# A decoder block on eight cores: the mixer rewritten for one sequence at a time in fp32, and the attention units reordered

## Chip, cores and metric

The kernel runs on the 8 cores of one Trainium2 chip. Each core has its own two of the 16 sequences and all the weights, and the cores don't speak to each other. The time is that of the device, in microseconds, for the slowest core.

## The reference

Per sequence of 128 tokens and 256 channels, three layers follow, each with a residual and a norm:

```python
x = _layernorm(x + attn(x, ...))         # mixer, gated layer
x = _layernorm(x + xattn(x, ctx, ...))   # self and cross attention
x = _layernorm(x + ffn(x, ...))          # mixture of experts, low rank
```

```python
# attn
qkv = _rms(x) @ w_qkv.T
q, k, v = jnp.split(qkv, 3, axis=-1)
w = jnp.exp(_rms(k))
y = sigmoid(_rms(q)) * (cumsum(w * v) / (cumsum(w) + 1e-06))
u, g = jnp.split(y @ w_swiglu.T, 2, axis=-1)
return x + u * silu(g) @ w_out.T
# xattn
ln_out = _ln(x)
# q, qx (16 heads each), k, v (8 heads): ln_out is divided by a scale,
# clamped, rounded to 8 bits, and projected; q, qx and k get a norm per head
# kx, vx: projections of ctx, kx with a norm per head
cat = concat(gqa(q, k, v), gqa(qx, kx, vx))
return round8(cat / smooth) @ wproj * scale
```

## The kernel before, in words

Every engine's program is written out by hand, with semaphores between them. The order of the code is the order of the work on each engine. SP issues the loads: `CHUNKS` lists the weights in pieces of 128 x 1024 fp32, `RAW_RING` of them are held at a time, and a load waits until the piece in its slot has been used.

*Precision.* Where fp32 products are wanted from the faster fp32r type, a value is split: ScalarE writes the high part (`split_high`, L316), VectorE or GpSimd the remainder (`split_low`, L332 and L324), and `three` makes three products. This holds for the weights qkv, kx, vx, ug, out and for the activations x, ctx, y and the hidden rows (`keep_high` L379, `keep_low` L383, `hidt` L889 and L1125). The weights q, k, v are split too, but their left side is an 8-bit number, exact in one part, so two products do. The weights `proj` and those of the last layer are used whole, in fp32.

*Front.* Both sequences pass it together. x is scaled by its root mean square (L1084), turned and split; qkv (L647) follows; the squares (L857), one root for both on GpSimd (L1019), the exponentials (L872), `w_wv` (L1110), the running sums by a product with a triangle (L671), the denominator and y (L1114 to L1118). Between these stand the eight context projections (`cross`, L662), then their statistics and norm (`context_norm` on GpSimd, L512 and L513).

*Gated layer.* Eight steps; in each TensorE makes gate and value for both sequences (L688, 256 columns, three products per block), ScalarE silu (L895), VectorE the product (L1133), and after the split TensorE adds the output product (L700). Then residual, norm (`ln_statistics`, `ln_root`, `ln_apply`), turning ("in"), scaling by four variants (L910), and rounding to 8 bits with a clip, an exponent, a step and a sum (`steps_of`, `round_off`, L1150 to L1178). The four variants are done one after another, for both sequences at once.

*Projections.* `project` (L557) makes 4 heads of 128 for one sequence into one bank of PSUM, the accumulator memory. VectorE takes the statistics (L443), GpSimd the roots for both sequences together (`head_root`, L463 to L475), VectorE applies the norm for sequence 0 (L489) and ScalarE for sequence 1 (L500); TensorE turns the result (L355), and ScalarE keeps it with scale and shift (`keep_heads`, L532).

*Units.* A unit is 4 heads of one sequence; there are 16 of them, in `lagged`, phase by phase with the two sequences in turn. For unit n TensorE does: score n (L574), turn of the probabilities n-1, one projection for a phase two ahead, one or two turns, output projection of n-3 (`project_out`, L604), weighing of n-1 (L593). VectorE: row_max (L1205), the rounding of n-3 (L1228), scaling of n-2 (L1214), statistics, clip and exponent, reciprocal, step, norm of q for sequence 0 every other unit, `split_low`. ScalarE: keep_probs, exponent n (L940), keep_heads, the norm of sequence 1 every other unit, `split_high`. GpSimd: normalise (L1050), the sum for the rounding (L1056), and the roots. The projections go round a ring of three banks (`PROJ_RING`), so a projection waits for the norm of the one three before.

*Fillers.* `stay_busy` (L361) is a run of transposes with no use but to keep TensorE going; 18 and 8 of them stand in the front, 4, 4, 10 and 20 around the turn of "in".

The last layer (from `low` on) is the same in both kernels.

Of the kernel before, what the change touches and what calls it, by code (L numbers as in the profile page):

```python
# [16 lines left out]
F32 = mybir.dt.float32  # L17
F32R = mybir.dt.float32r
# [6 lines left out]
P = 128  # L25
# [3 lines left out]
D = 256  # L29
# [24 lines left out]
RAW_RING = 10  # L54
SPLIT_RING = 9

CHUNKS = ([("qkv", 0), ("qkv", 1), ("kx", 0), ("vx", 0), ("kx", 1), ("vx", 1), ("ug", 0), ("ug", 1), ("out", 0),
           ("ug", 2), ("ug", 3), ("out", 1), ("k", 0), ("q", 0), ("v", 0), ("k", 1), ("v", 1), ("q", 1), ("q", 2), ("q", 3)]
          + [c for a in range(4) for c in (("proj", a), ("q", a + 4))]
# [4 lines left out]
WHOLE = ("proj", "low", "w1", "b1", "a2", "w2")  # L64
SPLIT = [c for c in CHUNKS if c[0] not in WHOLE]
SPLIT_NUMBER = {c: n for n, c in enumerate(SPLIT)}

ON_VECTOR = {c for c in SPLIT if c[0] in FOLDED or c[0] in ("qkv", "vx") or c == ("ug", 0)}

LOW_AT = {c: sum((d in ON_VECTOR) == (c in ON_VECTOR) for d in SPLIT[:n + 1]) for n, c in enumerate(SPLIT)}  # L70
# [3 lines left out]
VARIANTS = {"k": 1, "q": 0, "v": 2, "qx": 3}  # L74
# [10 lines left out]
TURNS = [("x",), ("ctx",), ("y",), ("kx", 0, 0), ("kx", 0, 1), ("in",), ("kx", 1, 0), ("kx", 1, 1), ("k", 0, 0), ("q", 0, 0), ("k", 0, 1)]  # L85
for _n in range(UNITS + 1):
    if _n >= 1:
        TURNS.append(("p", _n - 1))
    if 1 <= _n <= SEQS:
        TURNS.append(("k", 1, _n - 1))  # L90
    if (_n + 1) // SEQS < PHASES:
        TURNS.append(("q", (_n + 1) // SEQS, (_n + 1) % SEQS))
TURNS += [("xt",), ("mask", 0), ("mask", 1), ("choice", 0), ("choice", 1)]
TURN = {e: n for n, e in enumerate(TURNS)}

PROJECTED = [(kind, c, t) for kind, c in ([("k", 0), ("q", 0), ("v", 0), ("k", 1), ("v", 1)] + [("q", a) for a in range(1, PHASES)])
             for t in range(SEQS)]
PROJ_RING = 3  # L100
PROJ_BANKS = [0, 1, 2, 3, 4, 5, 4, 5, 0, 1] + [(2 + j) % PROJ_RING for j in range(SEQS * (PHASES - 1))]

NORMS = [("k", 0), ("q", 0), ("k", 1)] + [("q", a) for a in range(1, PHASES)]
NORM = {c: n for n, c in enumerate(NORMS)}
QN_RING = 4
NORM_RING = 4
# [8 lines left out]
def three(left, right):  # L115

    return ((left[0], right[0]), (left[1], right[0]), (left[0], right[1]))


def build(nc, a, out):  # L120
    whole = ExitStack()
    with whole:
        def new(name, shape, dt=F32, stack=whole):
            return stack.enter_context(nc.sbuf_tensor(name, shape, dt))

        def pair(name, shape, stack=whole):
            return [new(name + h, shape, F32R, stack) for h in ("_high", "_low")]
# [4 lines left out]
        def sems(names):  # L132
# [4 lines left out]
        split = pair("split", [P, SPLIT_RING, WIDTH])  # L137
# [12 lines left out]
        ln_den = new("ln_den", [P, 2, SEQS])  # L150
        ln_rstd = new("ln_rstd", [P, 2, SEQS])
        head_stats = new("head_stats", [P, NORM_RING, SEQS, UNIT, 3])
        head_rstd = new("head_rstd", [P, 2, SEQS, UNIT])
        head_shift = new("head_shift", [P, 2, UNIT])
        kx_stats = new("kx_stats", [P, 2, SEQS, UNIT, 3])
        kx_rstd = new("kx_rstd", [P, 2, SEQS, UNIT])
# [4 lines left out]
        qn = new("qn", [P, QN_RING, UNIT, P])  # L161

# [3 lines left out]
        ctxt = pair("ctxt", [P, DC, T], mix)  # L166
        upto = new("upto", [P, P], stack=mix)
        squares = new("squares", [P, D], stack=mix)
        ss_x = new("ss_x", [P, SEQS], stack=mix)
        ss_qk = new("ss_qk", [P, SEQS, 2], stack=mix)  # L170
        xnt = pair("xnt", [P, DC, T], mix)
# [23 lines left out]
        att.close()

# [30 lines left out]
        p_gu = [region[:, k * BANK:(k + 1) * BANK] for k in range(2)]  # L227
# [1197 lines left out]
```

## Time and profile before

| | us |
|---|---|
| median of 2 runs (231.12 to 231.41) | 231.27 |
| the profiled execution | 231.28 |
| its span, slowest core | 229.5 |
| spans of the 8 cores | 226.5 to 229.5 |

Busy: TensorE 196.8 us, VectorE 156.6, ScalarE 125.2, GpSimd 108.7. A row of the timeline gives start, length, engine, line, what is written from what, and how many instructions are merged; in brackets the idle time before it and what ended it. Two starts in a row give the true cost, as the shown lengths overlap at their ends. An fp32 matmul leaves two records, an fp32r matmul and a transpose one.

### The profile page before, as it was taken

Reading aid. Unit: us, or ns where it says so; the run is one execution under the profiler, and the core shown is the slowest. Engines: PE = TensorE matmul, PEld = TensorE weight load, DVE = VectorE, ACT = ScalarE, POOL = GpSimd, SP = SyncE. Lnnn points to the kernel's source line nnn. Section 1 sums busy time; section 2 is a strip of 40 time slices with the busy share of each in tenths; the row PEclk is TensorE's granted clock in tenths of the full one; section 3 lists DMA queues with packets and bytes.
Section 4 is the critical chain, followed back from the end, with each engine's and each line's share of the span. In section 5 each row is a group of like instructions: output and inputs, shape, how many; then the busy total and the mean of one; then the engine's idle time right before and its main releaser. Section 6 shows DMA issues by size and latency. Waiting matters only on the chain.

```text
span 229.5 us, 3417 instructions; the slowest of 8 cores (226.5 to 229.5 us)
## 1 busy us (share of the span) xinstructions
PE 196.8 (86%) x1099; PEld 167.5 (73%) x1099; DVE 156.6 (68%) x360; ACT 125.2 (55%) x328; POOL 108.7 (47%) x125
## 2 busy tenths in 40 slices
PE   6695999794978986989999999999987989899990
PEld 6583588694866766877888888888876877678770
DVE  0764395999499798789999996867448547412154
ACT  4666378688693849895947475757430025131200
POOL 3065456699708584646666666485440000212121
PEclk9798599999799996799999999999999999999998
DMA  6999927966120220200133123312000000000001
GB/s 159 296 318 343 340 85 194 254 201 199 73 85 9 91 69 24 91 1 3 57 130 98 41 60 126 126 59 91 0 4 0 3 0 0 0 0 0 0 3 46
DMA packets 6208, 21.09 MB, mean 92 GB/s; under 512 B 688, under 2 KB 816, under 8 KB 6192
## 3 DMA queue, kind: packets, MB, share of 16 engines
q1 hardware_dynamic: 6192, 20.89, 28.8%
q8 instruction: 9, 0.15, 0.3%
q14 instruction: 7, 0.06, 0.1%
HBM read 20.62 MB, written 0.26 MB: 91 GB/s over the span
## 4 chain that ended last, share of the span: by engine, by line
PE 28%; POOL 21%; issue 19%; DVE 16%; ACT 8%; DMA 4%; SPq 1%; POOLq 0%; DVEq 0%; ACTq 0%
POOL fsum L1056 7%; POOL head_rstd L464 5%; DMA raw<-in_kx 4%; POOL probs L1050 4%; PE region L769 4%; PE p_last L604 2%; PE region L662 2%; PE region L700 2%; PE region L805 2%; DVE split_low L332 2%; PE turn L355 2%; DVE hidt_low L1125 2%; PE region L688 2%; DVE head_stats L443 2%; ACT probs L940 2%
## 5 line engine op out<-in xcount | busy, mean ns | idle before, releaser
L604 PE MATMUL p_last<-raw,catq 128*128 128x256 f32 x128 | 31.2, 386 | 4.6 <-DVE catq L1228 4.6
L1050 POOL TENSOR_TENSOR probs<-probs,precip 128x512 f32<-128x512 f32 x16 | 17.2, 1077 | 32.8 <-DVE precip L1209 32.8
L604 PEld LDWEIGHTS p_last<-raw,catq 128*128 128x128 f32 x128 | 23.1, 190 | 9.3 <-DVE catq L1228 6.8
L324 POOL TENSOR_TENSOR split_low<-raw,split_high 128x1024 fp32r<-128x1024 f32 x7 | 17.8, 2557 | 17.7 <-ACT split_high L316 17.7
L940 ACT ACTIVATE probs<-cum,negmax 128x128 f32<-128x128 f32 x64 | 22.6, 374 | 5.5 <-DVE negmax L1205 4.1
L332 DVE SCALAR_TENSOR_TENSOR split_low<-raw,fold,split_high 128x512 fp32r<-128x512 f32 x24 | 24.3, 1052 | 0.0
L947 ACT ACTIVATE pt<-turn 128x512 f32<-128x512 f32 x16 | 9.6, 602 | 25.2 <-PE turn L355 25.1
L361 PE MATMUL cum<-ident 128*128 128x128 f32 x127 | 18.6, 303 | 2.0 <-POOL upto L1014 2.0
L1073 POOL TENSOR_TENSOR part<-act,weight 128x256 f32<-128x256 f32 x8 | 6.0, 753 | 29.7 <-ACT act L991 18.7
L1205 DVE TENSOR_REDUCE negmax<-cum 128x4 f32<-128x512 f32 x16 | 11.0, 687 | 12.4 <-PE cum L574 12.4
L361 PEld LDWEIGHTS cum<-ident 128*128 128x128 f32 x127 | 17.1, 160 | 2.4 <-POOL upto L1014 2.0
L557 PE MATMUL region<-split_high,xq 128*128 128x512 f32 x38 | 16.9, 444 | 2.2 <-DVE xq L1178 2.2
L464 POOL TENSOR_TENSOR head_rstd<-head_rstd,half_neg 128x8 f32<-128x8 f32 x10 | 17.1, 1712 | 0.8
L1056 POOL TENSOR_TENSOR fsum<-fy,fstep 128x512 f32<-128x512 bf16 x14 | 17.4, 1246 | 0.0
L316 ACT ACTIVATE split_high<-raw,fold 128x512 fp32r<-128x512 f32 x24 | 16.0, 730 | 0.0
L557 PE MATMUL region<-split_low,xq 128*128 128x512 f32 x38 | 15.5, 407 | 0.0
L316 ACT ACTIVATE split_high<-raw 128x1024 fp32r<-128x1024 f32 (+1 forms) x12 | 12.2, 1026 | 4.4 <-DMA raw<-in_qkv 2.0
L985 ACT ACTIVATE act<-region,vec 128x256 f32<-128x256 f32 x8 | 3.8, 474 | 18.4 <-PE region L805 17.3
L940 ACT ACTIVATION_READ_ACCUMULATOR probs<-cum,negmax 128x1 f32 x64 | 13.8, 215 | 0.0
L443 DVE BATCH_NORM_STATS2 head_stats<-region 128x6 f32<-128x256 f32 x34 | 12.6, 417 | 1.6 <-PE region L557 1.6
L1342 DVE TENSOR_TENSOR mixed<-act,cum 128x256 f32<-128x256 f32 x8 | 3.4, 420 | 14.8 <-PE cum L813 14.3
L489 DVE TENSOR_SCALAR qn<-region,head_stats,head_rstd 128x128 f32<-128x128 f32 x36 | 12.3, 403 | 1.7 <-POOL head_shift L475 1.5
(222 smaller groups left out, 540.2 us busy)
## 6 DMA issues: line engine op xcount, KB each, us to landing
raw<-in_q SPq DMA_DIRECT2D x8, 512.0 KB, 6.5
raw<-in_proj SPq DMA_DIRECT2D x8, 512.0 KB, 4.5
raw<-in_ug SPq DMA_DIRECT2D x4, 512.0 KB, 14.0
raw<-in_w SPq DMA_DIRECT2D x4, 512.0 KB, 4.3
raw<-in_kx SPq DMA_DIRECT2D x2, 512.0 KB, 8.7
raw<-in_vx SPq DMA_DIRECT2D x2, 512.0 KB, 9.9
raw<-in_out SPq DMA_DIRECT2D x2, 512.0 KB, 15.3
raw<-in_k SPq DMA_DIRECT2D x2, 512.0 KB, 13.0
```

Source lines behind the costliest of these rows:

```text
L316: last = act.activation(split[0][:, s % SPLIT_RING, cols], raw[:, n % RAW_RING, cols], ACT.Identity, scale=scale)
L324: pool.tensor_tensor(split[1][:, s % SPLIT_RING, cols], raw[:, n % RAW_RING, cols], split[0][:, s % SPLIT_RING, cols].bitcast(F32), ALU.su ...
L332: last = dve.scalar_tensor_tensor(split[1][:, s % SPLIT_RING, cols], raw[:, n % RAW_RING, cols], scale, split[0][:, s % SPLIT_RING, cols]. ...
L361: pe.transpose(cum[:, 0, 0:P], ident[:], ident[:])
L443: last = dve.bn_stats(stats[:, h:h + 2, :].rearrange("p h s -> p (h s)"), heads[:, h:h + 2, :].rearrange("p h d -> p d h"))
L464: return pool.tensor_tensor(rstd, rstd, half_neg[:], ALU.pow)
L489: last = dve.tensor_scalar(qn[:, item % QN_RING, h, :], heads[:, h, :], head_stats[:, n % NORM_RING, 0, h, 1:2], head_rstd[:, n % 2, 0, h: ...
L557: mm = pe.matmul(bank_of_item(kind, c, t), left, right, start=k == 0, stop=k == len(parts) - 1)
L604: mm = pe.matmul(p_out[:, t, :], catq[:, n % 4, h, :], whole_weights("proj", a, slice(h * D, (h + 1) * D)), start=n == 0 and h == 0, stop= ...
L940: last = act.activation(probs[:, n % 2, h, :], p_score[:, h, :], ACT.Exp, bias=negmax[:, n % 2, h:h + 1], accum_out=psums[:, n % 2, h:h + 1])
L1050: pool.tensor_tensor(probs[:, n % 2], probs[:, n % 2], precip[:, n % 2, :].unsqueeze(2).to_broadcast([P, UNIT, P]), ALU.mult).then_inc(p_n ...
L1056: pool.tensor_tensor(csum[:, n % 2], cy[:, n % 2], cstep[:, n % 2], ALU.add).then_inc(cat_sum, 1)
```

## The change

- Only the weights q, k, v are still split, always on VectorE. `three`, `keep_high`, `keep_low` and the splits of hidden rows are gone: qkv, kx, vx, ug and out are used whole, in fp32. `RAW_RING` is 13 instead of 10, `SPLIT_RING` 8 instead of 9.
- x is turned as it comes; the root mean square enters afterwards, in the means of k and q and in the weighing of v. Squares, roots, exponentials, running sums and y are done for each sequence by itself. Only one context projection (kx, 0, 0) stands ahead of the gated layer.
- The gated layer has 16 steps of one sequence: steps 0 to 7 are sequence 0, 8 to 15 sequence 1. Inside it stand another context projection, both of their norms (now like the heads' norm), the splits, the norm of sequence 0, its turn (step 11), its scaling by pairs of variants (`scale_in`, steps 11 and 12), its rounding (steps 13 and 14) and the projections of k, q and v for sequence 0 (steps 14 and 15). The fillers there are gone.
- `ORDER` puts the units of sequence 0 two phases ahead of those of sequence 1. Tables say in which unit each projection, norm and turn stands; there are 24 projections inside the units, six of them of the context in fp32. Norms are applied on ScalarE for q of sequence 1 and two others, on VectorE for the rest; roots are taken per item. Sequence 1 is turned, scaled and rounded in units 0 and 1.

```diff
-RAW_RING = 10
-SPLIT_RING = 9
+RAW_RING = 13
+SPLIT_RING = 8
...
+LEAD = 2
+ORDER = ([(a, 0) for a in range(LEAD)] + [(a, t) for b in range(PHASES - LEAD) for a, t in ((b + LEAD, 0), (b, 1))]
+         + [(a, 1) for a in range(PHASES - LEAD, PHASES)])
...
+PROJECT = {0: [("vx", 0, 0), ("v", 1, 0)], 1: [("k", 0, 1), ("q", 0, 1), ("q", 3, 0)], 2: [("v", 0, 1), ("q", 1, 1)],
...
+APPLY = {0: [("q", 1, 0), ("k", 1, 0)], 1: [("q", 2, 0)], 2: [("k", 0, 1), ("q", 0, 1), ("q", 3, 0)], 3: [("q", 1, 1)],
...
+PROJ_RING = 3
+PROJ_BANKS, _at = [5, 5, 3, 4, 5, 0, 1, 2], 0
+for _item in PROJECTED[len(EARLY):]:
+    if _item == ("vx", 0, 0):
+        PROJ_BANKS.append(5)
+    else:
+        PROJ_BANKS.append(_at % PROJ_RING)
+        _at += 1
```

The gated layer on TensorE, and the waits of a projection for its bank:

```python
for g in range(STEPS + 2):
    t, k = divmod(g, FC)
    ...
    if g == 11:
        turn_in(0)
    if g == 14:
        project(pe, ("k", 0, 0))
        project(pe, ("q", 0, 0))
    if g == 15:
        project(pe, ("v", 0, 0))
    if g < STEPS:
        wait(pe, hid_done, g - 1)
...
def wait_bank(pe, j):
    before = [i for i in range(j) if PROJ_BANKS[i] == PROJ_BANKS[j]]
    if before:
        item = PROJECTED[before[-1]]
        if item in KEPT_V:
            pe.wait_ge(v_kept, KEPT_V.index(item) + 1)
        else:
            wait_normed(pe, item)
```

VectorE and ScalarE at those steps and in a unit:

```python
# VectorE, gated layer, behind the product of step g
if g in low_at:
    split_low(dve, SPLIT[low_at[g]])
if g == 13:
    steps_of(0, 0)
    round_off(0, 0)
if g == 14:
    steps_of(0, 1)
    head_statistics(dve, ("k", 0, 0))
    head_statistics(dve, ("q", 0, 0))
    round_off(0, 1)
# VectorE, unit n
row_max(n)
if within(n - 3):
    cat_round(n - 3)
if n == 1:
    round_off(1, 1)
if within(n - 2):
    cat_scale(n - 2)
for item in APPLY[n] if 1 <= n < 14 else ():
    ...
```

**Order on TensorE, steps 13 to 15 of the gated layer.** After the change (region is the bank of gate and value or of the output, cum and p_last are banks that the projections borrow, xq are the rounded rows):

```order
L671 MATMUL region<-yt,raw 128x128 x4
L682 MATMUL region<-raw,hid 128x256
L535 MATMUL cum<-split_high,xq 128x512
L535 MATMUL cum<-split_low,xq 128x512
L535 MATMUL cum<-split_high,xq 128x512
L535 MATMUL cum<-split_low,xq 128x512
...
L671 MATMUL region<-yt,raw 128x128 x4
L682 MATMUL region<-raw,hid 128x256
L535 MATMUL p_last<-split_high,xq 128x512
L535 MATMUL p_last<-split_low,xq 128x512
```

The projections of sequence 0 now stand between the gated steps of sequence 1, and these wait behind them; before, all projections stood behind the last gated step.

**Order on TensorE, unit 6.** Before (kt and qt are turned keys and queries, pt the turned probabilities, catq the rounded result):

```order
L574 MATMUL cum<-kt_self,qt 128x128 x4
L355 MATMUL turn<-ident,probs 128x128 x4
L557 MATMUL region<-split_high,xq 128x512
L557 MATMUL region<-split_low,xq 128x512
L557 MATMUL region<-split_high,xq 128x512
L557 MATMUL region<-split_low,xq 128x512
L355 MATMUL turn<-ident,qn 128x128 x4
L604 MATMUL p_last<-raw,catq 128x256 x4
L593 MATMUL cum<-pt,v_self 128x256 x2
```

and after the change:

```order
L552 MATMUL cum<-kt_cross,qt 128x128 x4
L352 MATMUL turn<-ident,probs 128x128 x4
L535 MATMUL region<-split_high,xq 128x512
L535 MATMUL region<-split_low,xq 128x512
L535 MATMUL region<-split_high,xq 128x512
L535 MATMUL region<-split_low,xq 128x512
L535 MATMUL region<-raw,ctxt 128x512 x2
L352 MATMUL turn<-ident,qn 128x128 x4
L579 MATMUL p_last<-raw,catq 128x256 x4
L568 MATMUL cum<-pt,v_self 128x256 x2
```

A second projection, of the context, has come in ahead of the output projection; the rest of the unit is as it was.

**Order on ScalarE, unit 0.** Before (probs are the exponentials, qn a normed head, fy the scaled rows):

```order
L940 ACTIVATE probs,psums<-cum,negmax 128x128 x4
L532 ACTIVATE qt<-turn,vec 128x512
L500 ACTIVATE qn<-p_last,head_shift,head_rstd 128x128 x4
L316 ACTIVATE split_high<-raw,fold 128x512 x2
L947 ACTIVATE pt<-turn 128x512
```

and after the change:

```order
L847 ACTIVATE fy<-turn,in_shift,in_gain 128x128 x4
L880 ACTIVATE probs,psums<-cum,negmax 128x128 x4
L847 ACTIVATE fy<-turn,in_shift,in_gain 128x128 x4
L478 ACTIVATE qn<-region,head_shift,head_rstd 128x128 x4
L497 ACTIVATE qt<-turn,vec 128x512
L503 ACTIVATE v_cross<-p_last 128x512
L503 ACTIVATE v_self<-region 128x512
L321 ACTIVATE split_high<-raw,fold 128x512 x2
L887 ACTIVATE pt<-turn 128x512
```

Two scalings of sequence 1 and two keeps have come into the unit, all of them ahead of the split and of the probabilities of unit 0.

## Rows read from the trace of the kernel before

**Rows 1.** The page's first part: busy us, share of the span, instructions.

```profile
PE 196.8 (86%) x1099; PEld 167.5 (73%) x1099; DVE 156.6 (68%) x360; ACT 125.2 (55%) x328; POOL 108.7 (47%) x125
```

**Rows 2.** The chain of waits, 10 to 60 us: start, length, what.

```profile
15.43 0.47 ACT squares L857 x2
...
23.12 3.75 PE cum L671 x4
```

**Rows 3.** TensorE's timeline: start, length, line, count, idle time and releaser.

```profile
2.00 3.81 PE L361 MATMUL cum<-ident 128*128 128x128 f32 x18 [2.00 <-POOL upto L1014]
...
10.73 0.77 PE L647 MATMUL region<-split_high,xnt_high 128*128 128x512 f32 x1
...
35.51 0.39 PE L688 MATMUL region<-xnt_high,split_high 128*128 128x256 f32 x1
...
53.38 0.28 PE L700 MATMUL region<-split_low,hidt_high 128*128 128x256 f32 x1
56.74 0.55 PE L700 MATMUL region<-split_high,hidt_high 128*128 128x256 f32 x1 [3.08 <-DVE hidt_low L1125]
...
82.58 1.05 PE L574 MATMUL cum<-kt_self,qt 128*128 128x128 f32 x8
```

**Rows 4.** TensorE's timeline in the units.

```profile
123.50 1.05 PE L574 MATMUL cum<-kt_self,qt 128*128 128x128 f32 x8
124.39 0.60 PE L355 MATMUL turn<-ident,probs 128*128 128x128 f32 x4
124.75 0.48 PE L557 MATMUL region<-split_high,xq 128*128 128x512 f32 x1
...
125.77 0.60 PE L355 MATMUL turn<-ident,qn 128*128 128x128 f32 x4
126.20 1.89 PE L604 MATMUL p_last<-raw,catq 128*128 128x256 f32 x8
...
128.79 1.05 PE L574 MATMUL cum<-kt_cross,qt 128*128 128x128 f32 x8
...
166.25 1.05 PE L574 MATMUL cum<-kt_cross,qt 128*128 128x128 f32 x8
```

**Rows 5.** VectorE's timeline in the front and the units.

```profile
27.64 3.35 DVE L1116 RECIPROCAL den<-den 128x512 f32<-128x512 f32 x1
...
47.92 1.41 DVE L332 SCALAR_TENSOR_TENSOR split_low<-raw,fold,split_high 128x512 fp32r<-128x512 f32 x2
...
85.10 0.67 DVE L1205 TENSOR_REDUCE negmax<-cum 128x4 f32<-128x512 f32 x1
...
96.38 0.69 DVE L1205 TENSOR_REDUCE negmax<-cum 128x4 f32<-128x512 f32 x1 [0.75 <-PE cum L574]
...
119.48 0.68 DVE L1205 TENSOR_REDUCE negmax<-cum 128x4 f32<-128x512 f32 x1
...
121.28 0.74 DVE L443 BATCH_NORM_STATS2 head_stats<-region 128x6 f32<-128x256 f32 x2
...
122.79 1.36 DVE L489 TENSOR_SCALAR qn<-region,head_stats,head_rstd 128x128 f32<-128x128 f32 x4
```

**Rows 6.** ScalarE's timeline in the gated layer and in a unit.

```profile
49.30 1.32 ACT L316 ACTIVATE split_high<-raw,fold 128x512 fp32r<-128x512 f32 x2
...
120.19 0.37 ACT L940 ACTIVATE probs<-cum,negmax 128x128 f32<-128x128 f32 x1 [0.74 <-PE turn L355]
...
121.57 0.79 ACT L532 ACTIVATE qt<-turn,vec 128x512 f32<-128x512 f32 x1
122.23 1.52 ACT L500 ACTIVATE qn<-region,head_shift,head_rstd 128x128 f32<-128x128 f32 x4
```

**Rows 7.** Windows: stretch, length, busy PE, PEld, DVE, ACT, POOL; clock, DMA, GB/s.

```profile
23.00:29.00 6.00, 5.88 (x10) 3.37 (x11) 2.36 (x3) 2.04 (x3) 2.35 (x1) 0.50 0.98 339
57.00:59.50 2.50, 2.50 (x13) 2.50 (x13) 0.78 (x1) 1.65 (x3) 2.42 (x3) 0.50 0.59 197
60.00:67.00 7.00, 5.99 (x53) 5.51 (x51) 5.67 (x17) 5.73 (x10) 1.81 (x2) 1.00 0.02 3
```

More of the change, by code:

```diff
@@ L136, in build @@
         raw = new("raw", [P, RAW_RING, WIDTH])
-        split = pair("split", [P, SPLIT_RING, WIDTH])
+        split = [new("split" + h, [P, SPLIT_RING, WIDTH], F32R) for h in ("_high", "_low")]
         resid = new("resid", [P, SEQS, D])
@@ L317, in split_high, with split_low @@
                 last.then_inc(high_done, 1)
[L319 to L327 removed]
+        def split_low(dve, *chunks):
             for c in chunks:
@@ new lines, in heads_of, with of_engine, wait_normed, head_statistics @@
+        def heads_of(item):
+            return bank_of_item(item).rearrange("p (h d) -> p h d", h=UNIT)
+        def of_engine(item):
+            return sum((other in ON_SCALAR) == (item in ON_SCALAR) for other in NORMS[:NORM[item] + 1])
+        def wait_normed(eng, item):
+            eng.wait_ge(normed[item in ON_SCALAR], of_engine(item))
+        def head_statistics(dve, item):
+            n = NORM[item] % NORM_RING
+            dve.wait_ge(projected, PROJECTED.index(item) + 1)
+            heads = heads_of(item)
+            for h in range(0, UNIT, 2):
+                last = dve.bn_stats(head_stats[:, n, h:h + 2, :].rearrange("p h s -> p (h s)"),
+                                    heads[:, h:h + 2, :].rearrange("p h d -> p d h"))
+            last.then_inc(stat_done, 1)
@@ L526, in keep_heads, with turn_heads @@
+            last.then_inc(normed[True], 1)
+        def turn_heads(pe, item):
+            wait_normed(pe, item)
+            turns(pe, item, [qn[:, NORM[item] % QN_RING, h, :] for h in range(UNIT)])
+        def keep_heads(act, item):
+            kind, c, t = item
+            wait_turned(act, item)
             if kind == "q":
-                wait(act, scored, SEQS * (c - 3) + t + 1)
-                to, ln = qt[:, c % 3, t], 0 if c < PHASES // 2 else 2
+                n = ORDER.index((c, t))
+                wait(act, scored, n - QT_RING + 1)
+                to, ln = qt[:, n % QT_RING], 0 if c < PHASES // 2 else 2
@@ new lines, in project @@
+        def project(pe, item):
+            kind, c, t = item
+            j = PROJECTED.index(item)
+            need(pe, kind, c)
+            wait_bank(pe, j)
+            if kind in ("kx", "vx"):
+                wait_taken(pe, ("ctx",))
+                parts = [(ctxt[:, d, t * P:(t + 1) * P], whole_weights(kind, c, slice(d * BANK, (d + 1) * BANK))) for d in range(DC)]
+            else:
+                variant = VARIANTS["qx" if kind == "q" and c >= PHASES // 2 else kind]
+                pe.wait_ge(xq_ready, 2 * t + variant // 2 + 1)
+                parts = [(xq[:, t, variant, d, :], w) for d in range(DC) for w in weights(kind, c, slice(d * BANK, (d + 1) * BANK))]
@@ L676, in _ @@
[L676 to L683 removed]
+                    pe.wait_ge(weighed, t + 1)
+                    pe.matmul(cum[:, t, :], upto[:], w_wv[:, t].rearrange("p m d -> p (m d)"), start=True, stop=True).then_inc(cum_done, 1)
+                project(pe, ("kx", 0, 0))
```

935 lines of the change are left out of this document (427 added, 508 removed), and 3 rows, old and new, of the table PROJECT.

## The prediction

> **What bounds the kernel now.** I read four views. The page's first part [rows 1] makes TensorE (PE) the fullest engine, but that is an average over stages. The chain of waits [rows 2] shows the first stage: the squares of the mixer begin at 15.43 and only at 23.12 the running sums, since both sequences pass every step together. TensorE's timeline [rows 3] gives the borders: mixer projections 10.73, first product of the gated layer 35.51, score of unit 0 at 82.58. The timelines of the units [rows 4, 5] show score 0.89 (123.50 to 124.39), a turn of four blocks 0.36 to 0.43, a projection 1.02, then the output projection and weighing 2.59 together (126.20 to 128.79). The score of the last unit starts at 166.25 [rows 4], so 15 units take 83.7 us, 5.6 each; such a dense unit has 5.3 of TensorE work. The loop is therefore bound by TensorE, which does its instructions strictly in their order, with VectorE close behind [rows 1]. What follows the last unit is the same code in both kernels.
>
> Times run on the profiled execution's clock: 231.28 us for a span of 229.5, and the median of the runs is 231.27, so a difference in the span is added to 231.3.
>
> **Term A, up to the first gated product: 35.5 becomes 20.6.** x is turned while it is still raw, and no high or low part is formed. The filler transposes start at 2.00 and take 0.21 each at 1.2 GHz (18 in 3.81, [rows 3]); 12, the four turns and 6 more end at 6.6, where qkv can begin instead of at 10.73. An output projection of four fp32 products of 256 columns takes 1.73 (the 2.59 less 0.86 for weighing, which has half its columns), so 0.43 each; qkv has 12 such blocks, 5.2 us at 2.4 GHz. The clock is the unknown: the running sums at 23 to 29 us ran wholly at 1.2 GHz [rows 7]. At 1.2 until about 10 us it costs 1.7 more; the ends are 0.7 and 3.1. Sequence 0 is projected at 12.2. Squares to sums took 7.7 for both sequences [rows 2]; for one, with the squares of the other between, I take 3.2: sums at 15.4, done at 16.3. VectorE copies the context first, until 17.0; denominator 0.4, reciprocal 1.7 (half of 3.35 for 512 columns, [rows 5]), quotient 0.5, turning and copying 1.0: 20.6. The other seven context projections no longer stand here, and the transfers are no longer awaited. **-14.9.**
>
> **Term B, from there to the score of unit 0: 47.1 becomes 52.1.** Pure TensorE work: 16 steps of gated products (eight records of 128 columns like a score, 0.89) and one output product (0.43), 21.1; four turns 1.7, kx 1.75 (two fp32 products of 512 columns, 4 x 0.43), k, q, v of sequence 0 3.0, and behind the last step 4.7 of projections and turns: 31.5. The waits come from order. Step 5: the turn of kx stands behind VectorE's apply of 1.36, 2.0. Step 10: the same, and a fold, 1.3. Step 11: the turn of the normed rows waits for statistics, root and apply, 2.6. Step 14: between that turn and the first quantised pair ScalarE has silu, a split of 1.32 [rows 6], four scalings, silu, four scalings, silu (four operations of 128 columns take 1.4, [rows 6]), and VectorE then 2.4 of quantising: 8.6 us, of which TensorE fills 4.0, wait 4.6. Step 15: v waits for the second pair, and VectorE does behind the hidden product of step 14 a split-low of 1.4 (47.92, [rows 5]), three steps, two statistics and the rounding, together 4.3 and the latency; wait 4.5. Queued behind v are the gated products 15 and with them the end of sequence 1. At these two waits no filler stands. Before, a wait of 3.08 brought 1.2 GHz for the next 2.5 us and more [rows 3, 7], while the fillers at 60 to 67 us kept 2.4 [rows 7]: I add 3.3 for the clock and 2.3 for small waits at the end. Score of unit 0: 20.6 + 31.5 + 20.6 = 72.7 against 82.6. **+5.0**; without the clock +1.7, with all waits at pure work -15.6.
>
> **Term C, score of unit 0 to score of unit 15: 83.7 becomes 116.8.** 24 projections stand in the units instead of 12, six of them fp32 of 1.75. TensorE's work in units 0 to 14 is 4.5, 5.9, 4.9, 6.3, 6.3, 7.4, 7.1, 7.1, 7.4, 7.1, 5.7, 5.3, 5.3, 5.1, 5.1 (3.5 for score, output and weighing, 0.4 for the turn of the probabilities, 1.0 or 1.75 a projection, 0.4 a turn; the last two are as long as before): 90.4, +6.7 alone.
>
> To this come two kinds of wait. First, ScalarE in unit 0: scaling, exponentials (1.38, [rows 6]), scaling, norm of k 1.4, keep 0.7, two keeps of 0.5, split 1.3: 10.0. VectorE's split-low of q 3 waits for it and ends at 11.4 after the score; row_max of unit 1 stands behind it, and behind that a rounding and the norm of (q, 1, 0), 13.9. TensorE had reached (q, 0, 1), which needs that bank, at 8.1. It waits 5.9, falls to 1.2 GHz, and unit 2 begins at 20 instead of 10.4: +9.6. In the kernel before, two units from row_max to row_max took 11.3 (85.10 to 96.38, [rows 5]).
>
> Second, the ring of three banks. With two projections a unit the second finds its bank taken by an item of the unit before, whose norm stands in the present unit behind row_max. On VectorE: score end to row_max 0.2, row_max, cat_round and cat_scale 1.8, norm 1.36 (122.79, [rows 5]): 4.3 after the score's start, where TensorE is there at 2.3. On ScalarE: row_max, exponentials, norm 1.4 to 1.5: 4.65. So the wait is 1.9 or 2.3, in units 4 to 9, and 3.0 for both at unit 2. Units 5 to 9 become 10.1, 9.1, 9.5, 9.5, 9.5; units 2 to 4 become 8.0, 6.3, 8.3. Added: 11.6 in units 5 to 9, 5.1 in 2 to 4. 90.4 + 9.6 + 16.7 = 116.7. The new work of VectorE (five more statistics, three more norms, quantising of sequence 1, about 14 us) lies in these longer units: 8.5 in the fullest against 9.1. The splits and roots taken from GpSimd (POOL) cost nothing here. **+33.1.**
>
> **Sum.** -14.9 + 5.0 + 33.1 = +23.2: 231.3 + 23.2 = 254.5. I say 254. The tail gives nothing: its weights are asked for by unit 10 and are in long before.
>
> At one price a rule speaks against the change. Rows: a projection of four fp32r products of 512 columns takes 1.02 and an fp32 product of 256 columns 0.43, 3.4 times as much per column [rows 4]. The Trainium skill, FP8 and Floating Point Precision, section TensorE Precision Notes, has true FP32 as four passes through the array; that would be 0.51 a block. For the 92 blocks that are new in fp32 it would be up to 7 us more, 262 in place of 254.5. I keep the row.
>
> **The rivals.**
> 1. The ring waits are covered. For it: a turn and an output projection follow a wait, and VectorE may be earlier than I have it. Against: the norm cannot start before row_max of its own unit, and that needs the score. Then C is 90.4 + 9.6 = 100.0 (+16.3): 237.7.
> 2. ScalarE and VectorE run ahead, on the other side. The place is steps 11 to 15 and the ring: if their orders are early enough, the 14.8 of waits there (2.6, 4.6, 4.5 and most of the clock's 3.3) go as well: 222.9, and at pure work everywhere about 207. It decides from the point at which under half of my 47 us of waits are real (break-even is 23). For it: TensorE's timeline before has few waits of over 1 us. Against: the orders are fixed in the program, and before only one projection stood in a unit.
> 3. The clock. The 2 us waits of every unit bring 1.2 GHz, as 3.08 did [rows 3, 7]. Three to four us of work at half rate cost 1.5 to 2 in each of units 5 to 9: 262.
> 4. The front does not come earlier, because qkv runs cold to its end (3.1 for 1.7) and the small roots add 1: 257, inside the forecast's own range.
>
> **How the numbers follow.** Forecast (with 4) 0.70, own range 243 to 261; rival 1 0.14; rival 2 0.07; rival 3 0.09. A difference of 2% (4.6 us) is about what a measurement of this kernel can tell. Slower by over 2% (above 235.9) holds the forecast, rival 3 and most of rival 1: 0.84. Faster (below 226.6) is rival 2 with a little: 0.08. Between: 0.08, from the low end of rival 1 and the high end of 2. For 8 in 10 the range goes down to rival 1 and up to rival 3: 236 to 263.
>
> **What would show it.** Right: first gated product at 19 to 22; TensorE idle for over 3 us before L535 at steps 14 and 15, released by VectorE's xq; score of unit 0 at 70 to 76; row_max of unit 1 about 10 us behind that of unit 0, its split_low released by ScalarE; units 5 to 9 of 9 to 10 us with an idle of about 2 before L535, released by qn of VectorE or ScalarE; units 13 to 15 of 5.1. Wrong: a unit 0 score before 62, or units 5 to 9 of 7.5 or less. Then the time is under 240.

## The result, and the profile after

The changed kernel takes 261.28 us, median of 11 runs (260.31 to 263.94); the kernel before, run beside it, 231.02 (10 runs, 229.63 to 231.67). The ratio is 1.1325, 95% interval 1.129 to 1.1361: slower, by 30 us where 23 were forecast. The profiled execution took 261.99 with a span of 260.2.

| | forecast | measured |
|---|---|---|
| first gated product | 20.6 | 20.33 |
| score of unit 0 | 72.7 | 72.76 |
| from there to the score of unit 15 | 116.8 | 124.2 |
| from there to the end | 63.2 | 63.2 |

The page's first part, of the kernel after (against [rows 1]):

```profile
PE 208.9 (80%) x1053; PEld 165.0 (63%) x1053; DVE 141.0 (54%) x390; ACT 112.3 (43%) x321; POOL 81.4 (31%) x114
```

TensorE has 46 records fewer (x1053 for x1099) and is busy 12 us longer (208.9 for 196.8): an fp32 product leaves two records where three fp32r products left three, but a block of 256 columns takes 0.43 where the three took 0.35 (12.89 to 13.24 before), and more stretches run at a lower clock.

TensorE's timeline of the front, the gated layer and the borders of the units, after, on core 2, the slowest (against [rows 3]):

```profile
6.79 6.18 PE L622 MATMUL region<-raw,xrt 128*128 128x512 f32 x16 [0.42 <-DMA raw<-in_qkv]
15.01 2.44 PE L632 MATMUL cum<-w_wv,upto 128*128 128x512 f32 x4 [0.46 <-DVE w_wv L1041]
20.33 2.39 PE L671 MATMUL region<-yt,raw 128*128 128x128 f32 x16 [0.52 <-issue]
...
29.22 0.75 PE L352 MATMUL turn<-ident,qn 128*128 128x128 f32 x4 [1.44 <-DVE qn L467]
44.27 0.44 PE L352 MATMUL turn<-ident,xn 128*128 128x128 f32 x2 [2.06 <-DVE xn L1102]
53.03 0.47 PE L535 MATMUL cum<-split_high,xq 128*128 128x512 f32 x1 [4.34 <-DVE xq L1136]
62.50 0.77 PE L535 MATMUL p_last<-split_high,xq 128*128 128x512 f32 x1 [4.48 <-DVE xq L1136]
72.76 1.16 PE L552 MATMUL cum<-kt_self,qt 128*128 128x128 f32 x8
...
80.58 1.97 PE L552 MATMUL cum<-kt_self,qt 128*128 128x128 f32 x8 [2.97 <-ACT qt L497]
86.75 0.47 PE L535 MATMUL region<-split_high,xq 128*128 128x512 f32 x1 [2.02 <-issue]
...
196.99 1.05 PE L552 MATMUL cum<-kt_cross,qt 128*128 128x128 f32 x8
```

The reader is to see four waits in brackets, 12.3 us together, at steps 5, 11, 14 and 15, and who ends them: VectorE each time. At steps 11 and 15 it has its own list to finish first (a split-low of 1.40 at both); at step 14 it had itself stood idle for 2.49, until ScalarE was through with four scalings and the silu.

TensorE's timeline in units 5 and 6, after (against [rows 4]):

```profile
118.92 0.39 PE L535 MATMUL region<-split_low,xq 128*128 128x512 f32 x1
121.92 3.53 PE L535 MATMUL region<-raw,ctxt 128*128 128x512 f32 x4 [2.61 <-issue]
125.29 1.04 PE L352 MATMUL turn<-ident,qn 128*128 128x128 f32 x8
...
133.11 1.96 PE L535 MATMUL region<-raw,ctxt 128*128 128x512 f32 x4 [1.94 <-issue]
134.90 0.60 PE L352 MATMUL turn<-ident,qn 128*128 128x128 f32 x4
```

A wait for a bank of the ring shows as "issue". The context projection behind it takes 3.4 from start to start in unit 5, at a granted clock of 0.50, and 1.8 in unit 6 (133.11 to 134.90), at 1.00, though a wait stands before that one too. TensorE's clock in the stretches behind such waits and in the late units (windows of the kernel after; the eighth number of a row is the granted clock):

```profile
88.00:91.00 3.00, 3.00 (x12) 2.50 (x11) 1.52 (x4) 0.30 (x1) 2.43 (x6) 0.51 0.00 0
122.00:125.00 3.00, 3.00 (x4) 1.29 (x5) 0.00 (x0) 0.00 (x0) 2.05 (x3) 0.50 0.02 5
133.00:136.00 3.00, 2.89 (x12) 1.84 (x13) 2.40 (x10) 0.46 (x1) 2.30 (x3) 1.00 0.00 0
153.00:155.60 2.60, 2.60 (x5) 0.95 (x4) 0.55 (x2) 0.00 (x0) 2.52 (x4) 0.50 0.02 6
160.00:200.00 40.00, 34.72 (x201) 28.89 (x200) 23.95 (x65) 24.29 (x85) 17.71 (x20) 1.00 0.23 80
```

Four of the ring's waits, in units 1, 2, 5 and 8, are followed by 1.2 GHz; those in units 4, 6, 7 and 9 (133 to 136 is unit 6) are not. On cores 1, 3 and 5 of the same execution it is unit 7 and not 8. From row_max to row_max units 0 to 14 take 10.1, 9.3, 10.0, 6.2, 8.4, 11.8, 9.2, 9.8, 11.3, 9.8, 5.7, 5.7, 5.7, 5.7 and 5.1.

### The profile page after: what moved, and what is told of

Read it like the earlier page. It is cut to its first block, busy times and chain, and to the rows that moved or that the text cites. A ratio compares the mean times of both kernels' runs of the same rounds, so it can differ in the third digit from the quotient of the medians.

```text
span 260.2 us, 3385 instructions; the slowest of 8 cores (257.4 to 260.2 us)
## 1 busy us (share of the span) xinstructions
PE 208.9 (80%) x1053; PEld 165.0 (63%) x1053; DVE 141.0 (54%) x390; ACT 112.3 (43%) x321; POOL 81.4 (31%) x114
## 4 chain that ended last, share of the span: by engine, by line
PE 50%; issue 21%; DVE 9%; POOL 9%; ACT 8%; DMA 2%; POOLq 0%; SPq 0%; DVEq 0%; ACTq 0%
PE region L535 10%; PE p_last L579 5%; PE turn L352 5%; PE region L671 4%; PE cum L552 4%; PE region L734 3%; POOL fsum L997 3%; PE cum L568 3%; POOL head_rstd L445 3%; PE p_last L535 2%; PE region L622 2%; DMA raw<-in_qkv 2%; PE region L770 2%; DVE split_low L329 2%; ACT fy L847 2%
## 5 line engine op out<-in xcount | busy, mean ns | idle before, releaser
L445 POOL TENSOR_TENSOR head_rstd<-head_rstd,half_neg 128x4 f32<-128x4 f32 x24 | 26.2, 1092 | 2.0
L880 ACT ACTIVATE probs<-cum,negmax 128x128 f32<-128x128 f32 x64 | 22.5, 372 | 0.8 <-DVE negmax L1179 0.8
L535 PE MATMUL region<-raw,ctxt 128*128 128x512 f32 x20 | 12.9, 780 | 11.7 <-issue 11.7
L497 ACT ACTIVATE qt<-turn,vec 128x512 f32<-128x512 f32 x16 | 12.8, 798 | 20.0 <-PE turn L352 19.9
L671 PEld LDWEIGHTS region<-yt,raw 128*128 128x128 f32 x128 | 18.7, 217 | 2.4 <-issue 1.6
L671 PE MATMUL region<-yt,raw 128*128 128x128 f32 x128 | 19.2, 301 | 0.5 <-issue 0.5
L329 DVE SCALAR_TENSOR_TENSOR split_low<-raw,fold,split_high 128x512 fp32r<-128x512 f32 x24 | 17.8, 783 | 2.6 <-ACT split_high L321 2.6
L352 PEld LDWEIGHTS turn<-ident,qn 128*128 128x128 f32 x96 | 13.3, 159 | 9.3 <-issue 4.1
L352 PE MATMUL turn<-ident,qn 128*128 128x128 f32 x96 | 15.7, 301 | 2.5 <-DVE qn L467 2.1
L858 ACT ACTIVATE silu<-region 128x128 f32<-128x128 f32 x16 | 4.5, 280 | 30.4 <-PE region L671 29.6
L1148 DVE TENSOR_TENSOR hid<-region,silu 128x128 f32<-128x128 f32 x16 | 4.6, 289 | 20.5 <-ACT silu L858 20.5
## 6 DMA issues: line engine op xcount, KB each, us to landing
raw<-in_q SPq DMA_DIRECT2D x8, 512.0 KB, 12.3
raw<-in_out SPq DMA_DIRECT2D x2, 512.0 KB, 13.2
```

The source lines that it names most:

```text
L329: last = dve.scalar_tensor_tensor(split[1][:, s % SPLIT_RING, cols], raw[:, n % RAW_RING, cols], scale, split[0][:, s % SPLIT_RING, cols]. ...
L352: mm = pe.transpose(turn[:, n % 2, k * P:(k + 1) * P], block, ident[:])
L445: pool.tensor_tensor(rstd, rstd, half_neg[:, 0:UNIT], ALU.pow).then_inc(rooted, 1)
L497: act.activation(to, bank_of(item).rearrange("p (h t) -> p h t", h=UNIT), ACT.Identity, bias=lnv[:, 2 * ln + 1:2 * ln + 2], scale=lnv[:, 2 ...
L535: mm = pe.matmul(bank_of_item(item), left, right, start=k == 0, stop=k == len(parts) - 1)
L671: mm = pe.matmul(p_gu[g % 2][:, m * P:(m + 1) * P], whole_weights("ug", k // 2, slice(at, at + P)), yt[:, t, c, :], start=c == 0, stop=c = ...
```

## The experiments

**How the runs are compared.** They fell on several chips, and there the cores of both kernels show one of two mean granted clocks over the whole execution: about 0.92 to 0.99, or about 0.83 to 0.87, where most stretches up to 170 us show 0.81. The time is that of the slowest core, so one core at 0.81 sets it. In the runs of e1 to e4 the kernel before itself took 241.07, so their ratios aren't that of the first measurement, and the times in their expectations, which start from 261.3, are about 12 us too low for cores at 0.81: what is to be compared is the gain and the units. The table therefore sorts the cores of all runs by their clock (median span, in brackets the number of cores).

| kernel | time, median | cores at 0.92 and above | cores at 0.825 to 0.905 |
|---|---|---|---|
| before (four sets of runs) | 230.75 to 241.07 | 227.3 to 227.6 (128) | 237.6 to 238.3 (116), and four cores lower |
| after, first runs | 261.28 | 258.2 (95), and one at 0.919 | none |
| e5, the same kernel | 273.35 | 259.3 (8) | 270.1 (32) |
| e1 second projection late | 257.00 | none | 254.3 (32) |
| e2 second pair early | 269.52 | none | 265.4 (32) |
| e3 splits early | 269.22 | 254.6 (2) | 265.6 (30) |
| e4 fillers in the waits | 266.38 | none | 263.9 (32) |
| e6 keep first | 271.60 | 257.2 (4) | 268.2 (44) |
| e7 e1, e2 and e3 | 250.35 | 233.2 (4) | 247.6 (28) |
| e8 e7 and e6 | 249.12 | 231.6 (6) | 246.9 (34) |
| e9 e8, front idle | 236.40 | 233.0 (22) | 251.0 (2) |
| e10 before, denser front | 242.47 | 227.9 (10) | 239.1 (14) |
| e11 e8 and two moves | 246.16 | none | 243.2 (24) |
| e12 all | 230.65 | 227.1 (44) | 247.0 (2), and two cores lower |

**e5, the changed kernel again.**

> The changed kernel as it is, as the reference on this chip for the runs beside it. If the granted clock is lower here than in the first profile, both kernels are longer by about the same share: ratio to before 1.12 to 1.14. If it is mostly waits that make the changed kernel slower, a lower clock makes its ratio smaller, under 1.12, since waits don't grow with it.

It took 273.35 with the kernel before at 230.75 beside it, 1.185 times as long. Neither expectation held: the kernel before kept the full clock on all 64 cores of its 8 executions here, the changed one on 8 of 40. Windows of two cores of one execution of e5, core 3 first, then core 0:

```profile
4.00:12.00 8.00, 8.00 (x32) 5.83 (x31) 0.16 (x1) 2.57 (x9) 1.08 (x3) 1.00 0.98 275
12.00:30.00 18.00, 15.49 (x83) 11.61 (x82) 12.71 (x35) 7.48 (x19) 2.60 (x4) 0.82 0.93 314
60.00:110.00 50.00, 39.77 (x162) 31.72 (x163) 32.46 (x90) 30.04 (x82) 22.46 (x29) 0.71 0.31 95
```

```profile
4.00:12.00 8.00, 8.00 (x32) 5.83 (x32) 0.13 (x1) 2.57 (x9) 1.08 (x3) 1.00 0.92 260
12.00:30.00 18.00, 14.82 (x87) 10.60 (x86) 13.04 (x37) 8.38 (x22) 2.60 (x4) 1.00 0.92 316
60.00:110.00 50.00, 39.79 (x180) 31.28 (x180) 32.76 (x89) 32.55 (x91) 22.57 (x29) 0.85 0.31 95
```

The same work: core 3 falls to 0.81 at 12 us and is done at 271.1, core 0 stays at 1.00 except behind waits and is done at 257.7. The level, with what it does to the waits and the falls behind them, is worth 13 us, and no term of the forecast has it.

**e1, one wait of each unit.**

```diff
-for item in PROJECT.get(n, ()):
+for item in PROJECT.get(n, ())[:1]:
     project(pe, item)
 ...
     weigh(pe, n - 1)
+for item in PROJECT.get(n, ())[1:]:
+    project(pe, item)
```

> Only the place of the second (and third) projection of a unit changes on TensorE: behind weighing instead of ahead of the turns. Theory of the order (a projection waits for its bank, and everything behind it in TensorE's queue with it): the norm is done while the output projection and weighing run, units 4 to 9 fall from 8.4 to 11.8 us to 7 to 8, and the clock no longer falls there; 243 to 248 us against 261.3. Rival, the load of VectorE and ScalarE sets the longer units: they stay above 9 and the time is 257 or more.

Ratio 1.0668 (1.0638 to 1.0697) to a before of 241.07; 15.8 less than e5 on cores of the same clock, and no wait of over 0.6 is left in units 4 to 9. TensorE at the end of unit 5 of e1 and the start of unit 6:

```profile
124.15 2.27 PE L535 MATMUL region<-raw,ctxt 128*128 128x512 f32 x4
126.25 1.24 PE L552 MATMUL cum<-kt_cross,qt 128*128 128x128 f32 x8
127.31 0.70 PE L352 MATMUL turn<-ident,probs 128*128 128x128 f32 x4
127.75 0.53 PE L535 MATMUL region<-split_high,xq 128*128 128x512 f32 x1
```

The context projection stands behind the weighing and takes 2.1. Units 4 to 9 together take 53.1 in e1 and 68.8 in e5. Between cores at 0.81 the changed kernel is 32 longer than the kernel before (270.1 for 238), so the ring's waits and the clock behind them, not the added work, were half of what the change cost. The expectation held in its gain (13 to 18) and missed in its units: they take 8.2 to 9.9 here and not 7 to 8. The rival, VectorE's and ScalarE's load, named units above 9 and 257; at the full clock, in e9, which has this order among others, they take 7.0 to 8.6, which points at the level for most of it.

**e2 and e3, the waits of steps 14 and 15 and of unit 0.** VectorE, behind the hidden product:

```diff
 if g == 13:
     steps_of(0, 0)
     round_off(0, 0)
+    steps_of(0, 1)
+    round_off(0, 1)
 if g == 14:
-    steps_of(0, 1)
     head_statistics(dve, ("k", 0, 0))
     head_statistics(dve, ("q", 0, 0))
-    round_off(0, 1)
```

> VectorE quantises the second pair of variants directly behind the first, at step 13, where it sat idle for 5 us, instead of at step 14. Theory of the order: the wait of 4.5 us ahead of v at step 15 goes, with about 1 us of half clock behind it: 255 to 257 us. Rival, that wait only covers another one (end of the gated layer of sequence 1, norm of the first heads), so that unit 0 begins as late as before: 260 or more.

Ratio 1.1141 (1.1055 to 1.1227), 4.7 less than e5. The wait ahead of v at step 15 is gone, that of step 14 is 2.84, and the score of unit 0 starts at 68.03 instead of e5's 73.24. In e3 the splits are moved:

```diff
-high_at = {..., 13: 5, 15: 6}
+high_at = {..., 13: (5, 6), 14: (7,)}
-low_at = {..., 14: 5, 16: 6}
-late_high = {0: ("q", 3), 1: ...}
-late_low = {0: ("q", 3), 2: ...}
```

The low parts stand behind the rounding at step 13 and, for q3, where that of v1 stood.

> The splits of q 2, v 1 and q 3 are done in the idle stretch of steps 13 and 14 instead of behind it and in unit 0. Theory of the order: row_max of unit 1 no longer waits for ScalarE's list of unit 0, it comes 10 us after that of unit 0 now and 6 then; with 1.4 at step 15 the time is 254 to 257 us. Rival, unit 1 waits for the root and norm of (q, 2, 0) whatever the split does: only the 1.4 is won, 259 to 260.

Ratio 1.1184 (1.1137 to 1.1232), 4.5 less than e5. Unit 0 takes 8.1 instead of 10.2, the wait at step 15 falls from 4.39 to 3.07. Both gains are of the size expected, but unit 0 was to fall to 6: e11 shows that ScalarE's keep still held it. The wait of step 14 in e2, and that of step 15 in e3:

```profile
53.84 0.52 PE L535 MATMUL cum<-split_high,xq 128*128 128x512 f32 x1 [2.84 <-DVE xq L1136]
```

```profile
62.03 0.77 PE L535 MATMUL p_last<-split_high,xq 128*128 128x512 f32 x1 [3.07 <-DVE xq L1136]
```

**e4, the clock behind the waits.** 36 transposes ahead of the projections of steps 14 and 15, 16 ahead of the projection that waits in units 1, 2 and 4 to 9.

> Nothing is moved; transposes without use stand in TensorE's waits (36 ahead of the projections of steps 14 and 15, 16 ahead of the waiting projection in units 1, 2 and 4 to 9). Theory of the clock (the 7 us by which the forecast was short are half clock behind waits of 2 us and more): the waits stay, the work behind them runs at 2.4 GHz, 5 to 6 us in the units and 3 in the gated layer: 252 to 254 us. Rival, the clock is lost for another reason or is not on the path: 260 or more.

Ratio 1.1058 (1.103 to 1.1086), 6.2 less than e5 on cores of the same clock, where 7 to 9 were expected. TensorE in unit 5 of e4:

```profile
120.19 2.27 PE L706 MATMUL turn<-ident 128*128 128x128 f32 x16
122.85 2.36 PE L535 MATMUL region<-raw,ctxt 128*128 128x512 f32 x4 [0.39 <-issue]
125.04 1.22 PE L352 MATMUL turn<-ident,qn 128*128 128x128 f32 x8
```

In unit 5 of e5 the product took 3.75 and the clock fell to 0.50; here it takes 2.2 at 0.81, and unit 5 takes 11.7 for e5's 14.0; units 4 to 9 take 65.1 for 68.8. Where the clock had not fallen, the fillers return nothing.

**e6, ScalarE's order in units 10 to 13.**

```diff
+if n >= 10:
+    for item in TURN_AT.get(n, ()):
+        keep_heads(act, item)
 for item in APPLY.get(n, ()):
     ...
-for item in TURN_AT.get(n, ()):
-    keep_heads(act, item)
+if n < 10: ...
```

> On ScalarE, units 10 to 13, the keep of the turned q stands ahead of the norm of the next q instead of behind it. Theory: the 0.4 to 0.6 us by which units 10 to 13 are longer than unit 14 comes from this order, so row_max to row_max falls from 5.74 to about 5.3 there and the time by 1.3 to 2 us against e5. Rival (the longer units are TensorE's own work, a projection more than unit 14): 5.7 stays and the time moves by less than 0.4.

271.60 against 273.35: 1.75 less, 1.9 between cores of one clock. VectorE's timeline of e6, the row_max of units 11 to 13:

```profile
186.65 0.69 DVE L1183 TENSOR_REDUCE negmax<-cum 128x4 f32<-128x512 f32 x1 [1.03 <-PE cum L552]
191.94 0.69 DVE L1183 TENSOR_REDUCE negmax<-cum 128x4 f32<-128x512 f32 x1 [1.74 <-PE cum L552]
197.23 0.69 DVE L1183 TENSOR_REDUCE negmax<-cum 128x4 f32<-128x512 f32 x1 [1.75 <-PE cum L552]
```

They are 5.3 apart, in the kernel after 5.7. The ratio to before was 1.1795 (1.1743 to 1.1846).

**e7 and e8, the orders together.**

> The edits of e1, e2 and e3 together: the second projection of a unit behind the weighing, the second pair rounded at step 13, the splits of q2, v1 and q3 at steps 13 and 14 (their low parts behind both pairs). Theory (the three waits are separate, each ends by its own order): the gains add up, 20 to 26 us less than e5, ratio to before 1.02 to 1.05. Rival (a wait removed comes back at the next border, since ScalarE or VectorE is what bounds steps 11 to 15 and unit 0): no more than e1 alone, 1.06 to 1.07.

> e7 and e6 together. Theory: another 1.3 to 2 us less than e7; the ratio to before 1.015 to 1.045. It beats the kernel before only if units 1 to 9 come under 7 us on average, which their TensorE work of 6.3 to 7.4 at full clock does not leave room for at a granted clock of 0.81.

e7: 250.35, 23.0 less than e5, where the three alone were 15.8, 4.7 and 4.5: they add up but for 2 (22.5 between cores of one clock). Ratio 1.0853 (1.0832 to 1.0875). e8: 249.12, ratio 1.0799 (1.0778 to 1.0821), 1.2 less than e7, just under the 1.3 expected. Both ratios miss their expectation (at most 1.05 and 1.045), since the kernel before kept the full clock beside them (230.75) and they did not. What was not seen before stands in the spans: e7's cores that kept the full clock took 233.2 and e8's 231.6, 4 us from the kernel before.

**e9 and e10, what brings the level 0.81.** e9 is e8 without the 12, 6 and 8 fillers of the front; e10 is the kernel before with 20 instead of 8 fillers ahead of qkv and 16 ahead of the sums.

> e8 without the 12, 6 and 8 fillers of the front. In e8 every core's granted clock is 1.00 until 11 us, then 0.81 until 185. Theory (a TensorE that all cores keep busy from 2 us on brings the level 0.81, and it then stays): with idle time in the front the level stays at 1.00 on most cores, qkv runs at 0.50 and ends up to 3 us later, but the spans come to 232 to 236 instead of 247. Rival (the level comes from the fp32 products or from the chip's state, not from the fillers): 0.81 from about 12 us again, first gated product 0 to 3 us later, the time 249 to 252.

> The kernel before with fillers in the waits of its front: 20 instead of 8 ahead of qkv, and 16 ahead of the running sums, where TensorE waited 2.54 us and then ran at 0.50. Theory (a busy front brings the level 0.81 on all cores): the granted clock is 0.81 from about 12 us on for most of the program and the spans are 236 to 240 against 226 to 229. Rival (the fp32 products or the chip's state bring it): the clock stays 1.00 behind the sums, which are then done 1.5 to 3 us sooner, and the time is 227 to 231.

e9: 236.40 against e8's 249.12, ratio 1.0212 (1.0136 to 1.0289). Windows of TensorE's clock, core 2 of e8 and core 1 of e9:

```profile
12.00:30.00 18.00, 15.54 (x83) 11.63 (x82) 12.71 (x35) 7.39 (x20) 2.48 (x4) 0.81 0.90 305
60.00:110.00 50.00, 44.09 (x201) 36.55 (x200) 35.52 (x100) 31.20 (x89) 24.58 (x31) 0.75 0.31 95
110.00:180.00 70.00, 67.85 (x320) 54.76 (x320) 42.10 (x114) 38.65 (x124) 35.34 (x41) 0.83 0.23 72
180.00:225.00 45.00, 40.05 (x230) 33.47 (x228) 23.80 (x74) 12.95 (x38) 8.15 (x17) 1.00 0.00 1
```

```profile
12.00:30.00 18.00, 13.95 (x72) 9.26 (x71) 11.86 (x35) 8.32 (x23) 2.60 (x4) 1.00 0.94 315
60.00:110.00 50.00, 41.71 (x222) 33.97 (x221) 38.86 (x105) 33.53 (x99) 27.17 (x33) 0.93 0.30 95
110.00:180.00 70.00, 65.19 (x359) 53.87 (x359) 46.44 (x128) 41.87 (x135) 36.92 (x42) 1.00 0.20 72
```

The front is later, as it must be (TensorE's timeline of e9):

```profile
6.81 7.54 PE L620 MATMUL region<-raw,xrt 128*128 128x512 f32 x16 [1.66 <-DMA raw<-in_qkv]
...
21.62 2.02 PE L668 MATMUL region<-yt,raw 128*128 128x128 f32 x16 [0.52 <-issue]
```

The first gated product is 2.5 behind e8's 19.15, and still the time is 12.7 less, since 22 of 24 cores keep the full clock where 6 of 40 did in e8. e8 ran in another set; in the same set of runs e11 (below), with the fillers, kept it on none of 24. But the fillers don't decide it alone: in its first runs the changed kernel had them too and kept the full clock on 95 of 96 cores. e10 shows the reverse less clearly: 10 of 24 cores kept it, of the kernel before in the same set of runs 32 of 40. That kernel is near the edge by itself: all 64 cores kept the full clock in one set of runs, 14 of 88 in another.

**e11 and e12, the waits that were left.** e11 has two moves more than e8: in unit 0 ScalarE keeps (q, 1, 0) ahead of the norm of (k, 1, 0), and (kx, 0, 0) is turned at step 6. e12 adds e9's front, the splits of q5 to q7 one unit earlier, and in unit 2:

```diff
+if n == 2:
+    head_apply(dve, ("k", 0, 1))
 row_max(n)
...
+if n == 2:
+    head_apply_scalar(act, ("q", 0, 1))
 keep_probs(n - 1)
```

> e8 and two more moves: in unit 0 ScalarE keeps the turned (q, 1, 0) ahead of the norm of (k, 1, 0), for which the score of unit 1 waits 2.77 us in e8, and the turn of the first context keys stands at step 6 instead of 5 (1.44 us in e8). Theory: both waits go, units 0 to 1 fall from 8.8 to about 7.3, the first gated steps by 1.4: 3 us less than e8, 246. Rival (the next in the line, GpSimd's or VectorE's chain, ends last there): less than 1 us.

> e11 without the front's fillers as in e9, the splits of q5, q6 and q7 one or two units earlier (their low parts in units 3, 5 and 7, where VectorE has one norm less), and in unit 2 the norms of k and q of sequence 1 ahead of row_max and of keep_probs. Theory (waits and the 0.81 level are all that is left, and the work is the sum of both): the granted clock stays at 1.00 on most cores; from e9's 233 to 234 the two moves of e11 take 3, the splits 4 times 0.8, unit 2 another 2, spans of 225 to 229 and a time of 228 to 232; where the kernel before keeps 1.00 on its cores (spans 226 to 229) that is no change, where it falls to 0.81 on a pair (237 to 239) it is 3 to 4% less. Rival 1 (with the waits gone the cores are busy enough for 0.81 again): spans of 238 to 243 on most cores. Rival 2 (VectorE bounds units 3 to 9): they stay at 7 to 8.6 and the spans at 230.

e11: 246.16, 3.0 less than e8's 249.12 in another set of runs, 3.7 between cores of one clock; the ratio 1.0638 (1.055 to 1.0725) is to a before of 239.09. The wait of the score of unit 1 falls from 2.77 to 1.38:

```profile
71.68 1.35 PE L552 MATMUL cum<-kt_self,qt 128*128 128x128 f32 x8 [1.38 <-ACT qt L497]
```

e12: 230.65 (6 runs), the kernel before beside it 240.91 (11 runs), ratio 0.9557, interval 0.9507 to 0.9608. In five of its six executions all cores kept the full clock. The kernel before kept it on 14 cores of 88 there; where it does keep it, its time is 230.75 to 231, and the two are equal (227.1 against 227.3 to 227.6 for a core). So the 4% is the level, which e12 met on four of its 48 cores, and not less work or fewer waits than in the kernel before. Unit 2 of e12 on TensorE:

```profile
81.66 0.47 PE L535 MATMUL region<-split_high,xq 128*128 128x512 f32 x1 [0.84 <-issue]
85.00 0.63 PE L352 MATMUL turn<-ident,qn 128*128 128x128 f32 x4 [1.74 <-ACT pt L885]
87.64 1.16 PE L552 MATMUL cum<-kt_self,qt 128*128 128x128 f32 x8 [0.23 <-ACT qt L497]
```

The wait for the bank is 0.84 instead of 2.26 in e9, but 1.74 stand now behind it, so unit 2 falls from 10.1 only to 8.3. Units 4 to 9 come to 6.0, 7.9, 7.0, 7.0, 7.4 and 7.0, close to their pure work.

## Why the prediction came out as it did

The time, 261.3, lies inside the stated range of 236 to 263, but just above the forecast's own range (243 to 261), and next to the 262 of rival 3. The step that was mis-sized is the price of the ring of three banks in term C.

**Term A** held in its number, 20.33 for 20.6, by qkv at 6.79 for 6.6 and the sums at 15.01 for 15.4, and part of that is luck. The clock wasn't what I had weighed: the windows up to 34 us show 1.00 and then, on this core, 0.81 from 10 to 34, and nowhere 1.2 GHz. Core 0 of the same execution stayed at 1.00 there; it begins the gated layer 1.3 earlier and unit 0 3.5 earlier:

```profile
19.07 2.02 PE L671 MATMUL region<-yt,raw 128*128 128x128 f32 x16 [0.52 <-issue]
...
69.31 1.16 PE L552 MATMUL cum<-kt_self,qt 128*128 128x128 f32 x8
```

The other price for fp32, 0.51 a block, did not come: at 1.00 the four blocks of a context projection take 1.79 (133.11 to 134.90), 0.45 each, near the 0.43 of the forecast. That its 262 stands beside the measured time is chance.

**Term B** held in its sum on this core, 72.76 for 72.7, where the eight cores show 68.6 to 72.8, and nearly in the four large waits: 1.44 for 2.0 at step 5, 2.06 for 2.6 at step 11, 4.34 for 4.6 at step 14, 4.48 for 4.5 at step 15. e2 and e3 show that the last comes from VectorE's order, as said: with the second pair ahead of it the wait is gone, with the splits ahead of it it shrinks by 1.3. The order of ScalarE in unit 0 is confirmed by e3 too (8.1 for 10.2). Smaller misses made up for each other in the sum: the terms given as pure work (21.1, 1.7, 1.75, 3.0 and 4.7) add up to 32.3 and not to 31.5, and the level 0.81 lengthened the work up to 34 us, while the waits of steps 5, 10, 11, 14 and 15 were 13.2 for 15.0 and the small ones at the end 0.7 for 2.3.

**Term C** was mis-sized: 124.2 for 116.8. The mechanism stands: e1 moves one projection per unit, the waits go, and with them 15.8. By units the missing 7.4 is: units 0 and 1 together 19.4 for 20.0, though the forecast's single wait of 5.9 ahead of (q, 0, 1) came as two, 2.97 ahead of the score of unit 1, for ScalarE's keep, and 2.02 at the bank; unit 2 10.0 for 8.0, unit 5 11.8 for 10.1, unit 8 11.3 for 9.5, 5.5 in these three, and each of them has 1.2 GHz behind a wait of the ring; units 10 to 13 5.7 each for 5.7, 5.3, 5.3 and 5.1, 1.4; the rest within 0.3 a unit. So the step that failed is the ring's price: it has the wait and not the clock behind it, which I had left to rival 3. Rival 3 was right in kind, and its 262 is close to the measured time, but not by its own sum: it put the fall in each of units 5 to 9, where it came in two of them and in unit 2. e4, on cores at 0.81, took back 6.2 by filling the waits, and its windows show 0.81 from 72 to 170 us without a fall. The second, smaller miss is an order that the forecast overlooked, ScalarE's norm ahead of the keep: e6 brought units 10 to 13 to exactly the forecast's numbers.

Rivals 1 and 2, with the ring's waits hidden or ScalarE and VectorE ahead of TensorE, did not come. e12, which takes away the ring's waits of units 4 to 9 and that of step 15 and leaves 2.06 and 3.83 at steps 11 and 14, comes to 230.65, the time of the kernel before at the full clock, and not to rival 2's 222.9.

**What no term held** is the level 0.81. The first profile of the changed kernel has it on four cores only, for some 22 to 24 us (cores 2 and 3 from 10 to 34, cores 0 and 1 from 234 to 256, in the last layer), and so the prediction lies close. In e5 the same kernel has it on 32 of 40 cores, from 12 us to about 170, and takes 12 us more. e9 beside e11, and e12, show that on that chip leaving out the front's fillers kept it away on most cores; why the first runs, with the fillers, did not have it stays open. The Trainium skill, TensorE: Matmul & The Clock Gate, section Part 1: The HAM clock gate, describes a limit at 13/16 of the clock when three cores of a die run dense matmuls. The 0.81 of the rows agrees, and e9's gain from idle time in the front fits it. That page has the whole die fall; in these runs cores fell by pairs: in one execution of e7 cores 2 and 3 took 233.1 and 233.3 at 0.97, and cores 0 and 1 of the same die 246.5 and 246.4 at about 0.86. There the measurement decides.

Open is why only some of the ring's waits of about 2 us are followed by 1.2 GHz (unit 8 on some cores, unit 7 on others), what makes one set of runs bring the level 0.81 and another not, and why it ends where it does.

## What to carry to other kernels

Where one engine is bound and runs strictly in order, ask of each instruction that waits for a slot of a ring what the engine that frees the slot has to do first: moving the second projection behind the turns, the output projection and the weighing was worth 15.8 us, where the forecast had the added work of the units at 6.7. Waits removed one at a time added up here (25.0 singly, 23.0 together), so each is worth pricing by itself. Fillers can cost more than their slots: measure with and without them, on all cores and on more than one chip, and compare cores of equal granted clock before a ratio is believed.

## What the hardware showed that was not expected

- A level of the granted clock of 0.81 beside 1.00 and 0.50. In the profiles of e1 to e8 and e11 the cores that have it take it at 12 to 14 us of the program (16 to 22 in e10), by pairs, and lose it at 164 to 178 us, whatever the kernel is doing then: in e8 the clock is 1.00 from 180 to 225 us with TensorE busy for 40.05 of 45. (The expectation of e9 has 185 for this.) It costs 10 to 15 us: 258 against 270 for the changed kernel, 231.6 against 246.9 for e8, 227.5 against 238 for the kernel before.
- Without fillers ahead of it, qkv took 7.5 us in e9 for 5.4 in e8 (6.2 on a core at 0.81), though the windows of e9 show a granted clock of 1.00 from 4 to 30 us and not the expected 0.50. Leaving out 26 fillers cost 2.5 us up to the first gated product and made the whole 12.7 shorter.
